# Order of VectorE and ScalarE work in the first tiles, and tile 0's down product inside tile 2's first pair

### What does this kernel compute?

```python
x = x + _L0_xattn_ref(_layernorm(x), ctx_2048)        # blockwise quantised x @ ctx^T
xt = _layernorm(x)
probs = softmax(xt @ w_router); topk_p, topk_idx = top_k(probs, 4)
basis = silu(xt @ w_gate) * (xt @ w_up)               # 8 blocks of 256 columns
mixed = einsum('tek,tki->tei', mix[topk_idx], basis)  # mix: from amplitudes ** 2
out = sum over e of coeff * (mixed @ w_down)
shared = silu(xt @ shared_w_gate) * (xt @ shared_w_up) @ shared_w_down
x = x + out + shared
```

### What does the change do?

On VectorE in tile 1: the lane chain of weight group 4 goes ahead of combine(0, 3), attention(2, 0) ahead of scale_h(0), attention(2, 1) ahead of split_h(0); low half 9 and stats(3) go behind combine(1, 0), with z_lo(2) between them. At the end of tile 1, finish(0) comes behind the first of four max_ctx; before, it stood in tile 2 behind combine(1, 3). In tiles 2 and 3 attention(u, 0) goes ahead of scale_h, and in tile 2 attention(3, 1) ahead of split_h. finish is split into two functions that are called one behind the other.

On ScalarE: silu(1, 1) goes ahead of norm1(3).

On TensorE: down(0) goes from the end of tile 1 to step 3 of tile 2's first pair; flip_ctx(1) goes from that step to step 6, behind attend(3, 0); spread_w(5) from step 7 of pair 0 to step 1 of pair 1 in tile 1; spread_ctx(1) from step 1 to step 4 of pair 0 in tile 2. No instruction is added or removed.

```diff
@@ ScalarE, tile t
+                if t == 1:
+                    silus(1, 1)
                 if ahead:
                     norm1(t + 2)
-                silus(t, 1)
+                if t > 1:
+                    silus(t, 1)
@@ TensorE, tile t
                 if t == 2:
-                    shared[3] = lambda: flip_ctx(1)
+                    shared[3] = lambda: down(0)
+                    shared[6] = lambda: [attend(u, 0), flip_ctx(1)]
                 if front:
-                    shared[6] = lambda: attend(u, 0)
+                    shared.setdefault(6, lambda: attend(u, 0))
...
-                    zero[7] = lambda: spread_w(5)
                 if t == 2:
-                    zero[1] = lambda: spread_ctx(1)
+                    zero[4] = lambda: spread_ctx(1)
...
-                pair(t, 1)
+                pair(t, 1, {1: lambda: spread_w(5)} if t == 1 else {})
...
-                if t == 1:
-                    down(s)
@@ VectorE, tile t
+                if t == 1:
+                    lane_chain = lane_w(4)
                 combine(s, 3)
-                if t == 2:
-                    finish(0)
-                if t == 1:
-                    lane_chain = lane_w(4)
+                if t <= 3:
+                    attention(u, 0)
                 hid_chain = scale_h(s)
+                if front and t > 3:
+                    attention(u, 0)
+                if t == 1:
+                    scales_w(lane_chain, 4)
                 if t == 2:
                     ctx_chain = lane_ctx(1)
-                if front:
-                    attention(u, 0)
+                if t <= 2:
+                    attention(u, 1)
                 split_h(hid_chain, s)
                 if t == 1:
-                    scales_w(lane_chain, 4)
                     keep_up_back(3)
-                if front:
+                if front and t > 2:
                     attention(u, 1)
...
-                    lo_w(9)
-                if ahead:
+                if ahead and t > 1:
                     stats(t + 2)
...
                 combine(t, 0)
+                if t == 1:
+                    lo_w(9)
...
                 if t > 1:
+                    scale_out()
                     finish(s)
                 if front:
                     z_lo(u)
+                if t == 1:
+                    stats(3)
...
                     for c in range(NB, 2 * NB):
+                        if c == NB + 1:
+                            scale_out()
+                            finish(0)
                         max_ctx(c)
```

More of the change, by code:

```diff
@@ L1422, in split_h, with scale_out, finish @@
                 ch.end()
-            def finish(t):
+            def scale_out():
                 nc.vector.tensor_tensor(out_scale[:], hid_unscale[:], w_back[:, DOWN:DOWN + 1], ALU.mult
                                         ).then_inc(out_scaled, 1)
+            def finish(t):
                 dve.wait_ge(down_full, t + 1)
@@ L1602, in _ @@
                 early, late = ctx_turns(t)
-                combine(s, 3)
-                if t == 2:
-                    finish(0)
                 if t == 1:
                     lane_chain = lane_w(4)
+                combine(s, 3)
+                if t <= 3:
+                    attention(u, 0)
                 hid_chain = scale_h(s)
+                if front and t > 3:
+                    attention(u, 0)
+                if t == 1:
+                    scales_w(lane_chain, 4)
                 if t == 2:
                     ctx_chain = lane_ctx(1)
-                if front:
-                    attention(u, 0)
+                if t <= 2:
+                    attention(u, 1)
                 split_h(hid_chain, s)
                 if t == 1:
-                    scales_w(lane_chain, 4)
                     keep_up_back(3)
-                if front:
+                if front and t > 2:
                     attention(u, 1)
```

### Where does the old version spend its time?

How to read it: one execution, slowest core, us unless ns; L and a number is a source line. 1 busy time by engine, 2 the same in 40 slices (tenths; PEclk the granted TensorE clock), 3 DMA queues, 4 the chain that set the end, 5 groups by cost and what they waited for, 6 DMA issues and landing times.

```text
span 579.9 us, 7855 instructions
## 1 busy us (share of the span) xinstructions
PE 535.6 (92%) x2576; PEld 255.1 (44%) x2576; DVE 396.3 (68%) x1123; ACT 235.8 (41%) x345; POOL 204.6 (35%) x236
## 2 busy tenths in 40 slices
PE   0349999799799999999999999999999999999997
PEld 0124444344344444444444444444444444444445
DVE  5977898798976577868575677777573747563322
ACT  4687885525324233343333342333333333423210
POOL 2531153535714136545413135735414141311110
PEclk9999999989899999999999999999999999999999
DMA  8724431021222313122213212223121211111110
GB/s 287 274 91 145 164 110 28 18 42 49 59 53 63 102 37 92 45 46 56 46 47 106 40 44 49 55 54 56 40 52 28 55 36 29 47 27 37 28 37 18
DMA packets 68184, 39.05 MB, mean 67 GB/s; under 512 B 55216, under 2 KB 55984, under 8 KB 68144
## 3 DMA queue, kind: packets, MB, share of 16 engines
q1 hardware_dynamic: 68144, 38.56, 25.3%
HBM read 21.24 MB, written 4.19 MB: 44 GB/s over the span
## 4 chain that ended last, share of the span: by engine, by line
PE 74%; DVE 7%; issue 3%; POOL 2%; DMA 1%; ACT 1%; SPq 0%; DVEq 0%; POOLq 0%; ACTq 0%
PE gate L1026 29%; PE up L1026 29%; PE even L1056 10%; DVE x L1301 2%; PE odd L1008 2%; PE odd L948 1%; PE even L948 1%; DMA zT_hi<-z_hi 1%; DVE gate_up L1516 1%; DVE down_lo L1516 1%; DVE part L1393 1%; POOL gain L588 0%; POOL ctx_in L557 0%; PE up L1083 0%; PE gate L1083 0%
## 5 line engine op out<-in xcount | busy, mean ns | idle before, releaser
L1026 PE MATMUL gate<-gate_up,zT_hi 128*128 128x512 f16 x592 | 176.8, 380 | 0.1
L1026 PE MATMUL up<-gate_up,zT_hi 128*128 128x512 f16 x592 | 176.6, 380 | 0.0
L744 ACT ACTIVATE silu<-gate,w_back 128x512 f32<-128x512 f32 x74 | 50.8, 686 | 196.1 <-PE gate L1026 195.4
L1026 PE MATMUL up<-gate_up,zT_lo 128*128 128x512 f16 x296 | 112.7, 381 | 0.0
L1026 PE MATMUL gate<-gate_up,zT_lo 128*128 128x512 f16 x296 | 112.4, 380 | 0.0
L1026 PEld LDWEIGHTS gate<-gate_up,zT_hi 128*128 128x128 f16 x592 | 58.1, 100 | 66.5 <-issue 1.7
L1393 DVE SCALAR_TENSOR_TENSOR part<-up,coef,silu 128x256 f32<-128x256 f32 x126 | 55.0, 477 | 47.0 <-PE up L1026 42.3
L1026 PEld LDWEIGHTS up<-gate_up,zT_hi 128*128 128x128 f16 x592 | 57.1, 98 | 63.6 <-issue 0.3
L604 POOL TENSOR_TENSOR hid<-hid,part 128x256 f32<-128x256 f32 x47 | 34.6, 735 | 136.5 <-DVE part L1393 136.5
L588 POOL TENSOR_TENSOR gain<-var,minus_half 128x1 f32<-128x1 f32 x16 | 11.4, 713 | 135.1 <-DVE neg_mean L1315 135.1
L1026 PEld LDWEIGHTS gate<-gate_up,zT_lo 128*128 128x128 f16 x296 | 29.0, 98 | 35.3 <-issue 0.6
(11 more groups left out here) (211 smaller groups left out, 815.2 us busy)
## 6 DMA issues: line engine op xcount, KB each, us to landing
ctx_in<-in_ctx SPq DMA_DIRECT2D x16, 256.0 KB, 3.8
x_in<-in_x SPq DMA_DIRECT2D x16, 256.0 KB, 3.0
out<-y_out SPq DMA_DIRECT2D x15, 256.0 KB, 2.2
stage<-in_L_ffn_w_gate SPq DMA_DIRECT2D x2, 1024.0 KB, 7.5
stage<-in_L_ffn_w_up SPq DMA_DIRECT2D x2, 1024.0 KB, 5.0
stage<-in_L_ffn_shared_w_gate SPq DMA_DIRECT2D x1, 1024.0 KB, 8.0
stage<-in_L_ffn_shared_w_up SPq DMA_DIRECT2D x1, 1024.0 KB, 8.9
ctx_qT<-in_L_ffn_w_up SPq DMA_DIRECT2D x1, 1024.0 KB, 12.2
```

The source lines that it names most:

```text
L744: nc.scalar.activation(silu[:, k % 2, :], gate_ps[k % 2][:], ACT.Silu, scale=w_back[:, n:n + 1] if t else 1.0 / LN_GAIN).then_inc(silu_don ...
L1026: mm = nc.tensor.matmul(ps[:], zT[a][:, t % 2, kc, :], wgu[:, n - 1 + i, w, kc, :], start=(m == 0), stop=(m == 3 * KC - 1))
```

### How fast was the old version?

| | |
|---|---|
| median of 3 runs | 582.1 us (579.84 to 582.28) |
| the profiled execution | 581.68 us, span 579.9 us |
| TensorE busy | 535.6 us (92% of the span) |
| VectorE busy | 396.3 us (68%) |
| ScalarE busy | 235.8 us (41%) |
| POOL busy | 204.6 us (35%) |

### What did the forecast say?

VectorE's path to its combine of pair 0, tile 2, was taken to set the time through route(3), not TensorE's earlier pauses. Terms -2.06 + 0.92 - 1.04 - 0.85 = -3.0 us gave 579.1, range 576.8 to 581.1.

### Did it help?

Run time went down by 0.5%.

The median fell from 582.01 us (6 runs, 579.84 to 583.10) to 578.09 us (6 runs, 576.37 to 579.78); the ratio is 0.995 with a 95% interval of 0.9929 to 0.9972. The kernel is faster by about 0.5%, 0.3 to 0.7%. The forecast was 579.1, its range 576.8 to 581.1. The profiled execution took 578.32 us, its span 576.5 (before 581.68 and 579.9).

The account below looks back on a forecast made before the run.

Parts of the forecast that it names:

- rival A: Clock falls at a new TensorE pause: 579.5 us if at route(2), 580.1 if at flip_ctx(1); chance 0.2.
- Step 1: Start of tile 1: attention(2,0) partly fills VectorE's 0.76 us wait for POOL; VectorE 0.3 us earlier.
- Step 2: Around low half 9: tile 2's power freed, z_lo waits 0.6 us, low half 10 at 103.9, route(2) at 105.5.
- Step 3: Tile 3's power stays held, but silu(1,1) ahead of norm1 gains 1.64 us; down weights' low half 2.06 earlier.
- Step 4: down(0) inside tile 2's first pair: the 2.04 us pause and low clock go, 18 matmuls in 3.88 us.
- Step 5: finish(0) ahead of combine(1,3): loss of 0.92 us on VectorE; new TensorE pauses of 0.3 and 1.5 at flip_ctx(1).
- Step 6: Tile 2's start: attention(3,0) moves into the POOL wait, gain 1.04 us; VectorE's wait for TensorE goes, gain 0.85.
- The price of 1.87: Cost in us of a clock fall, from down(0) taking 5.75 us instead of 3.88; used to price new pauses.
- the rule weighed in the prediction: Skill warns only of pauses longer than 1.55 or 2.04 us; by it, neither new TensorE pause costs anything.
- Rival B: POOL and VectorE meet more kindly at low half 10 or z_lo: 578.4 us for one, 577.8 both; chance 0.2.
- Rival C: VectorE waits at finish(0) for down(0), gain used up if that ends at 122.9; 582.6 to 584.1 us; chance 0.07.

Follow-up runs that it names:

- e1: The kernel before with only the change's TensorE edits, VectorE and ScalarE as before: 581.79 us, ratio 1.0011 to the kernel before.
- e5: The change with the gate product of tile 2's pair 1 done twice, 12 matmuls more on TensorE: 577.31 us, ratio 0.9922 to the kernel before.
- e3: The change with silu(1,1) behind norm1(3) on ScalarE again: 580.72 us, ratio 0.9997 to the kernel before.
- e4: The change with stats(3) and z_lo(2) ahead of low half 9 on VectorE: 577.71 us, ratio 0.9943 to the kernel before.
- e8: The change with finish(0) behind combine(1,3) in tile 2 again, down(0) staying in the first pair: 578.37 us, ratio 0.9949 to the kernel before.
- e7: The change with attention(3,0) behind scale_h(1) and lane_ctx(1) in tile 2 again: 579.77 us, ratio 0.9968 to the kernel before.
- e2: The change with TensorE's old order and finish(0) behind combine(1,3), so VectorE and ScalarE moves only: 579.78 us, ratio 0.9981 to the kernel before.
- e6: The change with stats(3) and z_lo(2) ahead of low half 9 and the gate product repeated: 574.86 us, ratio 0.9886 to the kernel before.

### Why was the prediction right, point by point?

The forecast was right in direction, mechanism and, within what the runs tell, size: 3.0 us predicted, 3.23 in the trace, 0.5% (0.3 to 0.7%) in the times. The terms of the sum, each measured from row to row, are -2.22 us up to the down weights' low half (forecast -2.06), +0.95 from there to combine(1,3) (+0.92), and -1.98 from hid_max to stats2(3), at 134.13 before and 130.76 now (-1.04 and -0.85 together); from combine(1,3) to hid_max it is 2.51 us in both. Each is within 0.2 us of its forecast, so the size was not luck.

**What sets the time.** That TensorE's pauses ahead of route(3) are not the price is shown twice: taking the 2.04 us pause away alone gives 0.65 us and no measurable time (e1), and 12 more matmuls on TensorE cost nothing (e5). The pause at route(3) grew, as said, to 3.86 us; the 4.2 forecast was too long for the reason that follows under rival A.

**Step 1**, 0.3 earlier: stats2(2) starts 15.09 us after tile 1's start, before 15.50, so 0.4. The wait at hid_max went from 0.76 to 0.55, the bounds being 0 and 0.76.

**Step 2**: low half 10 at 103.64 (103.9 forecast). z_lo takes 1.22, 0.53 of it a wait (0.6 forecast); the add was held by low half 9, 2.76 us instead of 0.73.

**Step 3**: the power of tile 3 stays held, 2.59 us to 106.39 (106.65), x_max 107.92 (108.2), down weights 110.67 (110.95), with 2.75 us between these two as taken. Each is some 0.27 early: 0.12 of it is this execution's prologue, the rest are steps 1 and 2. The rows gave 1.41 us for norm1 (106.88 to 108.29) where the prediction took 1.5; from the end of the power to x_max it is 1.53. e3 shows the gain of silu(1,1): 1.43 plus 0.42. e4 shows the cause of the remaining wait of 1.16 us, which the prediction named: once the power is out of the low half's way, the wait is gone.

**Step 4**: down(0) at 114.15, no pause, 18 matmuls in 3.9 us at clock 1.00.

**Step 5**: from the down weights' low half to combine(1,3) 11.38 us instead of 10.43, so 0.95 for the 0.92. The new pauses are 0.24 and 1.31 (0.3 and 1.5 forecast). What was wrong here is the word loss: e8 shows that with finish(0) behind the combine the same time goes into waiting.

**Step 6**: e7 gives 1.17 for the 1.04; the 0.85 us wait at attention(3,3) is gone.

**Rival A** did not show. In the profile of the change the clock is 1.00 in every window from 104.90 to 147.00, across the pauses at route(2) and flip_ctx(1). In e5 the same pauses are there (1.39 us at route(2); 1.93 at flip_ctx(1) with attend(3,0) inside), and the mean clock is 1.000 in six runs of six; so the usual fall belongs to the pause at route(3). Whether the two runs of the change at 0.994 had a second fall or a long one, as in the profile of e4, is open.

Part of what made the rival look near is a step of mine: I worked out the pauses from start to start (2.1 at route(2), 4.2 at route(3)) and set them beside 1.55 and 2.04, which the profile counts from the modelled end of the matmul before, some 0.16 us later; the route was also 0.4 early. The profile gives 1.38. The price of 1.87 has the same mistake: 5.75 runs from 116.48 to the modelled end of the last matmul, 3.88 from start to start. The next matmul started at 122.06, so like for like it is 5.58 - 3.88 = 1.70, which is also what the fall behind route(3) cost (1.69, e5).

On the rule weighed in the prediction (the Trainium skill, TensorE: Matmul & The Clock Gate, section HAM oscillation — how this bites in real kernels): for the change's own pauses ahead of route(3) e5 agrees with it, none of them let the clock fall. The fall after 2.04 us in the trace of before still speaks against it. But I had made too much of the order by length: e1 kept its clock through 2.79 and 3.15 us and e2 through 1.78, while the kernel before lost it behind 2.04. What decides between such pauses no run here shows.

**Rival B** did not come about by itself, since the power lost to low half 10 as it had to low half 9; e4 made both halves true by hand (a power of 1.04 us, a z_lo of 0.69) and won 1.26 us, for the 1.3 that the rival priced. **Rival C** did not come near: down(0) ended 1.5 us ahead of y_out.

**Median and trace.** The medians differ by 3.92 us, the ratio says 2.9, the trace 3.2 to 3.4. Part of the scatter is how much the clock fell: the change's spans are 574.6 at a mean clock of 1.000, 576.0 to 576.5 at 0.997 and 577.9 to 578.0 at 0.994, so that with six runs a median can land on another step. It is not all: ten runs of e7, all at 0.997, have spans of 576.2 to 579.0.

### What carries over to other kernels?

Find the pause that ends last and follow back what sets it, before pricing a pause of the busiest engine: work taken off TensorE here came back as a longer wait, and work added to it was free. When an engine that must wait anyway loses its clock by it, giving it work to repeat in that wait can pay (1.7 us of 578 here). It kept the mean clock at 1.000 in 11 runs of 11 (e5 and e6), though the times of each still lie 2 to 3 us apart. Keep POOL's powers on 128x1 out of the stretch in which VectorE writes a long product of two operands, and look at who asks first: here the powers came 0.03 and 0.16 us after the low half and waited for all of it.

### What did the runs show that I had not expected?

Pauses of nearly the same length end differently: behind 3.15 us at route(3) the clock stayed at 1.00 in e1 and fell in e8, and behind 2.04 us it fell in the kernel before. And at one mean clock the executions of one kernel still differ by up to 2.8 us (e7), so that a gain of 1 us is read better from distances inside a trace than from six runs. Repeating 12 matmuls made the kernel faster: with them the ratio is 0.9886 (0.9859 to 0.9913) in e6, without them 0.9943 (0.9924 to 0.9962) in e4, whose order is otherwise the same. The down weights' low half holds POOL too: its add x_v of 128x512, 1.27 us at 152.02, takes 4.46 us at 110.75 in the change and ends 1.1 us after the low half.
